# The shifted image's average from border sums ahead of the gathers, with all gathers and masks in one queue order

## The chip, the cores and the metric

One Trainium2 chip, 8 cores, each with two of the 16 images; no core needs another's data. The time of a run is that of the slowest core, in microseconds (us). Engines by the profile's names: PE (TensorE), DVE (VectorE), ACT (ScalarE), POOL (GpSimd), SP (the queue that issues plain DMAs).

## What is computed

x is 16 x 224 x 224 x 32, float32. Every layer adds something to x that starts from a group norm of x (16 groups of 2 channels, over the whole image):

```
x = x + shift(gn(x))     # dy, dx = int(clip(mean(gn(x)) @ W + b, 0, 28)); moves down and right, zeros come in
x = x + conv3x3(sign(gn(x)), sum of 4 sign(W)) + b
x = x + relu(spectral(gn(x)) + gn(x) @ W.T + b)   # a 32 x 32 block of modes, mixed by R
x = x + relu(spectral(gn(x)) + gn(x) @ W.T + b)
```

The sign needs the mean of the shifted sum x + shift(gn(x)), because that mean is the threshold of sign(gn(.)). The shift's distances need the mean and variance of x.

## The kernel before, in words

Each image lies in SBUF as 128 partitions (4 row lanes x 32 channels) by 56 lines of 224, cut into 14 units of 4 lines (896 elements a partition, 459 KB in all). `image[0]` and `image[1]` are the two images. Phases 0 and 1 are the convolution of image 0 and image 1, 2 and 3 the first spectral layer, 4 and 5 the second; unit u = 14 x phase + n. The main loop writes all work by hand in the order of u, on each engine; engines meet only at semaphores.

- **Shift.** DVE takes the statistics of image 0 (`means_0`, `take_mean`, `take_var`, `scales`, `wish`, `offsets`) and writes `start[0]`. POOL then issues 14 indirect gathers (`gather`, L353) into the 9 buffers of `moved`, each one unit shifted. DVE masks a strip of 28 columns of each (L910), and adds the tile to the image (`add_shifted`, L934; four line adds L929 in the first two units). Each add also sums its result, `center` (L941) adds the sums up, PE averages them (L429), and `centered` writes the threshold `m1`. Only then `signs` (L975) writes chunks of 8 lines. For image 1, POOL masks five of the tiles (L365, L367), and the adds lie in units 4 to 11 of phase 0.
- **Convolution.** PE: `conv_line` (L449, 6 matmuls) and `conv_edges` (L464, L470) of unit u, `turn` (L515, transposes) of unit u-1, `columns` (L527) of unit u-2. DVE adds the result to the image (`add`, L991), ACT copies what was turned and squares the image for the next norm. Edge lines go to other lanes by DMAs from SP.
- **Spectrum of image 0**, within phase 1: statistics (`means_of`), `turn_rows`, `take_rows`, `stationaries`, then 16 sets of `mix` matmuls (L584), each with 512 KB of R, in units 20 to 24. R goes through the six `ring` buffers, which the gathers use before; `load_r` on POOL loads set s+6 once set s is used (four more buffers serve later layers).
- **SP** loads image 0, then image 1; from the 11th unit of image 1 on, each load waits for a gather. ACT sums and squares image 1 unit by unit (L663) meanwhile and writes the convolution's matrices (`conv_matrices`, L692, L695).

## Time and profile before

| what | us |
|---|---|
| runs of the kernel before | 432.46, 432.97, 433.73 (median 432.97) |
| the profiled execution, its own time | 432.22 |
| its span, slowest core (core 5) | 430.7 |
| spans of the 8 cores | 424.5 to 430.7 |
| busy in the span: PE, DVE, ACT, POOL | 336.7, 266.2, 179.9, 87.0 |

The span runs from the first to the last instruction of the slowest core; the execution's own time is 1.5 us more. A timeline row gives when something starts and how long it runs; what stands in brackets is the idle time of the engine before it, and what ended it.

### The profile page before, as it was taken

The numbers are of one execution on the slowest core, as the hardware profiler recorded it, in microseconds if no ns is written. First come the engines' busy times: TensorE is split into PE (matmuls) and PEld (weight loads), VectorE is DVE, ScalarE is ACT, GpSimd is POOL, SyncE is SP. The second block draws the span as 40 slices with busy tenths as digits, with TensorE's granted clock in tenths as the row PEclk, the third lists the DMA queues.
The fourth block names the chain that finished last, engine by engine and source line by source line (L and its number), as shares of the span: only waits on it lengthen the run. The fifth ranks groups of instructions, "written<-read, shape, count | busy, mean of one in ns | idle before, by whom it ended". The sixth has DMA issues, their size and how long they took to land.

```text
span 430.7 us, 10121 instructions; the slowest of 8 cores (424.5 to 430.7 us)
## 1 busy us (share of the span) xinstructions
PE 336.7 (78%) x3688; PEld 202.8 (47%) x3688; DVE 266.2 (62%) x537; ACT 179.9 (42%) x360; POOL 87.0 (20%) x110
## 2 busy tenths in 40 slices
PE   0011003879889799999899999998999998989994
PEld 0011001445445455666556666665766664556452
DVE  2865697559996747647556436566335658467543
ACT  1009947258556446344366434446554432000000
POOL 9104820077700101321101003000203100200000
PEclk9999999699999889999999999999999999999999
DMA  7999998178802633986503627600726922793455
GB/s 180 317 312 325 308 296 233 26 206 246 236 2 68 218 78 86 287 269 231 196 1 89 209 81 195 215 2 3 237 57 191 271 117 85 230 363 132 170 225 204
DMA packets 21345, 77.51 MB, mean 180 GB/s; under 512 B 2864, under 2 KB 2992, under 8 KB 21296
## 3 DMA queue, kind: packets, MB, share of 16 engines
q0 software_dynamic: 11456, 46.41, 35.2%
q1 hardware_dynamic: 9840, 30.45, 21.3%
q8 instruction: 31, 0.51, 0.5%
q14 instruction: 18, 0.15, 0.1%
HBM read 60.73 MB, written 12.85 MB: 171 GB/s over the span
## 4 chain that ended last, share of the span: by engine, by line
PE 59%; DMA 13%; DVE 12%; issue 8%; POOL 2%; ACT 2%; SPq 2%; DVEq 1%; ACTq 0%; POOLq 0%
PE main L483 14%; PE turned L515 10%; PE side L584 6%; PE main L449 5%; DMA image<-in_x 5%; PE vps L527 5%; DMA ring<-in_R 5%; PE main L498 4%; PE side L568 3%; PE main L464 3%; PE side L561 3%; DMA ring<-in_x,start 3%; PE turned L483 2%; DVE stat L1053 2%; DVE image L991 2%
## 5 line engine op out<-in xcount | busy, mean ns | idle before, releaser
L703 ACT ACTIVATE tout<-turned 112x512 f32<-112x512 f32 x112 | 61.1, 594 | 118.5 <-PE turned L515 114.1
L483 PE MATMUL main<-image,wnorm 128*128 128x448 f32 x188 | 77.9, 552 | 0.1
L384 POOL DMA_DIRECT2D ring<-in_R x52 | 28.0, 541 | 210.1 <-PE side L584 167.8
L515 PE MATMUL turned<-slate,image 128*112 128x128 f32 x448 | 61.9, 283 | 4.4 <-DVE image L991 4.0
L663 ACT ACTIVATE junk<-image,nk 128x896 bf16<-128x896 f32 x56 | 58.0, 1038 | 2.5 <-DVE image L994 2.5
L515 PEld LDWEIGHTS turned<-slate,image 128*112 128x112 f32 x448 | 49.0, 136 | 19.0 <-issue 18.6
L483 PEld LDWEIGHTS main<-image,wnorm 128*128 128x128 f32 x188 | 33.7, 189 | 33.3 <-issue 33.2
L991 DVE SCALAR_TENSOR_TENSOR image<-main,cbias,image 128x896 f32<-128x896 f32 x28 | 32.0, 1144 | 17.5 <-PE main L470 13.6
L994 DVE SCALAR_TENSOR_TENSOR image<-main,image 128x896 f32<-128x896 f32 x28 | 30.0, 1087 | 18.3 <-PE main L498 15.4
L527 PE MATMUL vps<-tout,slate 112*32 112x128 f32 x896 | 35.7, 277 | 0.5 <-ACT tout L703 0.5
L353 POOL DMA_INDIRECT ring<-in_x,start x19 | 22.5, 1187 | 59.1 <-DVE start L899 54.7
L584 PE MATMUL side<-ring,stat 128*32 128x128 f32 x736 | 28.6, 276 | 4.7 <-DVEq L1066 4.0
L449 PE MATMUL main<-conv_in,cfull 128*128 128x448 bf16 x120 | 28.8, 382 | 2.1 <-DVE conv_in L975 2.1
L1000 DVE SCALAR_TENSOR_TENSOR image<-main,image 128x896 f32<-128x896 f32 x19 | 20.3, 1087 | 16.0 <-PE main L498 10.4
L527 PEld LDWEIGHTS vps<-tout,slate 112*32 112x32 f32 x896 | 22.7, 109 | 7.6 <-issue 7.5
L663 ACT ACTIVATE junk<-image 128x896 bf16<-128x896 f32 x14 | 13.1, 936 | 31.4 <-DMA image<-in_x 31.4
L584 PEld LDWEIGHTS side<-ring,stat 128*32 128x32 f32 x736 | 18.6, 109 | 13.3 <-issue 13.3
L422 PE MATMUL side<-mv,searly 128*128 128x1 f32 x4 | 0.9, 296 | 30.4 <-DVEq L833 29.4
L1074 DVE TENSOR_TENSOR wide<-side,slate 128x512 f32<-128x512 f32 x14 | 9.6, 688 | 24.1 <-PE side L584 24.1
L429 PE MATMUL side<-sm,searly 128*128 128x1 f32 x4 | 0.9, 298 | 28.3 <-DVE sm L941 28.3
L830 DVE BATCH_NORM_STATS2 mixed<-image 128x6 f32<-128x448 f32 x28 | 16.1, 619 | 10.7 <-DMA image<-in_x 10.6
L934 DVE SCALAR_TENSOR_TENSOR image<-ring,lin,image 128x896 f32<-128x896 f32 x17 | 19.4, 1145 | 0.0
(175 smaller groups left out, 513.3 us busy)
## 6 DMA issues: line engine op xcount, KB each, us to landing
ring<-in_R POOLq DMA_DIRECT2D x52, 512.0 KB, 6.1
image<-in_x SPq DMA_DIRECT2D x28, 448.0 KB, 13.0
out<-image SPq DMA_DIRECT2D x28, 448.0 KB, 2.9
conv_in<-in_R POOLq DMA_DIRECT2D x12, 512.0 KB, 9.7
conv_in<-conv_in SPq DMA_DIRECT2D x20, 114.0 KB
shared<-shared SPq DMA_DIRECT2D x8, 114.0 KB
slate<-in_late SPq DMA_DIRECT2D x1, 660.0 KB, 6.8
shared<-in_L_conv_W SPq DMA_DIRECT2D x1, 576.0 KB, 18.3
```

The lines of the kernel that those rows point to most:

```text
L353: pool.indirect_dma_start(out=moved[at % SHIFT_RING], out_offset=None, in_=x_gather, in_offset=bass.IndirectOffsetOnAxis(ap=start[b][:, 0: ...
L384: nc.gpsimd.dma_start(rbuf[slot], ins["R"][k // 2, :, s]).then_inc(r_in[slot], 16)
L449: nc.tensor.matmul(banks[:, h, 0:PAIR], cfull[:, tap, :], sign_line(c, UL * n + 2 * h, tap), start=(tap == 0), stop=False, skip_group_chec ...
L483: nc.tensor.matmul(banks[:, h, 0:PAIR], wnorm[b][:], image[b][:, first:first + PAIR], start=True, stop=False, skip_group_check=True)
L515: last = nc.tensor.transpose(turned[0:HALF, h, P * l:P * (l + 1)], image[b][:, first:first + HALF], con["k_ident"])
L527: last = nc.tensor.matmul(vps[32 * l:32 * l + 32, P * g:P * (g + 1)], con["k_dctj"][:, h, :], tout[u % TOUT][:, h, P * l:P * (l + 1)], sta ...
L584: last = nc.tensor.matmul(to[32 * g:32 * g + 32, P * (s % 4):P * (s % 4 + 1)], stat[:, part, s, g, :], rset[r_slot(at)][:, g, part, :], st ...
L663: nc.scalar.activation(junk[taken[0] % 2][:], view, func, accum_out=total, **scale_bias).then_inc(junk_done, 1)
L703: nc.scalar.activation(tout[u % TOUT][:, h, :], turned[0:HALF, h, :], ACT.Copy).then_inc(a_copied, 1)
L991: nc.vector.scalar_tensor_tensor(out=here, in0=banks, scalar=cbias[b][:], in1=here, op0=ALU.add, op1=ALU.add, accum_out=csum[ph][:, n:n + ...
L994: nc.vector.scalar_tensor_tensor(out=here, in0=banks, scalar=0.0, in1=here, op0=ALU.max, op1=ALU.add, accum_out=csum[ph][:, n:n + 1]).then ...
L1000: nc.vector.scalar_tensor_tensor(out=here, in0=banks, scalar=0.0, in1=here, op0=ALU.max, op1=ALU.add).then_inc(main_added, 1)
```

## The change

- **Average without the gathers.** The mean of x + shift(gn(x)) is worked out from x's own mean, less the rows and columns that the shift pushes out of the image. `last_rows` and `last_cols` sum those borders as the image comes in, `outside` (DVE, about 12 small instructions) picks what counts once dy and dx are known and gives PE the sum. `add_shifted` keeps no sums, and `center` is gone. `signs` of chunk c waits for the tiles of its own lines alone.
- **POOL masks.** All tiles but the first two of each image are masked on POOL, one multiply each; the mean that was subtracted is now put into the image by `bias_strip` (DVE) and by ACT's `lower_strip` for the first two units. Tiles go in the order of the units, into 11 buffers (two new ones); from tile 22 on only these two are used, so that R can have the ring.
- **Order.** One add of a tile per unit, five tiles ahead of the convolution (`TILES_AHEAD`), for both images in one sequence of 28. R's sets 0 to 5 are issued after gather 21; all others stand behind the last mask.
- **Image 1.** PE sums its first 8 units (`sum_x1`), ACT squares 10 ahead of the convolution and the rest in units 0 to 3, ACT issues its last 6 loads and the `late` constants. Its chain of averages runs one step per unit from `CHAIN_AT` = 4 on (units 4 to 8).
- The variance of the spectrum of image 0 moves from unit 16 to unit 17. The scratch for POOL's DMA descriptors is set to 8192 bytes.

```diff
-SHIFT_UNITS = tuple(range(2, 8)) + (0, 1) + tuple(range(8, UNITS))
-ROW_TILES = (6, 7)
-POOL_MASKS = (3, 5, 9, 11, 13)
-MASK_LAG = 3
+SHIFT_TILES = NB * UNITS
+ROW_UNITS = 2
 R_ALIAS = 4
-SHIFT_RING = RING + 3
-MATRICES_AFTER = 8
-X1_AHEAD = 10
-LOWER_AT = 2
+MOVED = 11
+LAST_MOVED = 2
+X_ORDER = (12, 13) + tuple(range(12))
+X1_AHEAD = 8
+X1_SQUARES_AHEAD = 10
...
+CHAIN_AT = 4
...
+TILES_AHEAD = 5
+LAST_ROWS = MAXOFF // QG
+TAIL = LINES - LAST_ROWS
...
-        moved = [t[:, 0:UN] for t in ring]
+        moved = [t[:, 0:UN] for t in ring[0:5]]
         moved += [masked[:, 0:UN]] + [ubuf[0][:, t, :, :].rearrange("p r c -> p (r c)")[:, 0:UN] for t in range(2)]
+        moved += [ring[5][:, 0:UN]] + [sb(f"moved{i}", [P, UN])[:, :] for i in range(2)]
...
+        def moved_slot(at):
+            return at % MOVED if at < 2 * MOVED else MOVED - LAST_MOVED + (at - 2 * MOVED) % LAST_MOVED
...
+            for n in X_ORDER:
                 load_x(0, n)
-            for n in range(UNITS):
-                if n == 3:
-                    sp.dma_start(wraw, ins["L1_conv_W"].rearrange("p (m t c) -> p m t c", m=4, c=C)).then_inc(w_in, 16)
-                if n >= X1_AHEAD:
-                    sp.wait_ge(gathered[n % SHIFT_RING], 16 * (n // SHIFT_RING + 1))
+            sp.dma_start(wraw, ins["L1_conv_W"].rearrange("p (m t c) -> p m t c", m=4, c=C)).then_inc(w_in, 16)
+            for n in X_ORDER[0:X1_AHEAD]:
                 load_x(1, n)
-            sp.dma_start(packed["late"][:], ins["late"]).then_inc(late_in, 16)
...
+            def gather(at):
+                before = moved_before(at)
+                if before is not None:
+                    pool.wait_ge(shift_added, before + 1)
...
+            def mask_strip(at):
+                pool.wait_ge(gathered[moved_slot(at)], 16 * moved_gathers(at))
+                strip = moved[moved_slot(at)].rearrange("p (l q) -> p l q", q=SIZE)[:, :, 0:MAXOFF]
+                nc.gpsimd.tensor_tensor(strip, strip, cm[at // UNITS][:].unsqueeze(1).to_broadcast([P, UL, MAXOFF]),
                                         ALU.mult).then_inc(strip_masked, 1)
...
-                elif at < SETS:
-                    pool.wait_ge(main_full, UNITS + max(1, s))
+                elif at < RING:
+                    pool.wait_ge(shift_added, 1 + max(a for a in range(SHIFT_TILES) if moved_slot(a) == (s if s < 5 else 8)))
...
-            for j in range(UNITS):
-                gather(0, j)
+            for at in range(UNITS):
+                gather(at)
+                if at - 2 >= ROW_UNITS:
+                    mask_strip(at - 2)
+            mask_strip(UNITS - 2)
+            mask_strip(UNITS - 1)
             pool.wait_ge(start_ready, 2)
-            for j in range(UNITS + MASK_LAG):
-                if j < UNITS:
-                    gather(1, j)
-                if j - MASK_LAG in POOL_MASKS:
-                    mask_strip(j - MASK_LAG)
+            for at in range(UNITS, SHIFT_TILES):
+                gather(at)
+                if UNITS + ROW_UNITS <= at - 2 < 2 * MOVED - 3:
+                    mask_strip(at - 2)
+                if at == 2 * MOVED - 1:
+                    mask_strip(at - 2)
+                    mask_strip(at - 1)
+                    for s in range(RING):
+                        load_r(0, s)
+                if at > 2 * MOVED - 1:
+                    mask_strip(at - 1)
+            mask_strip(SHIFT_TILES - 1)
             for k in range(4):
-                for s in range(SETS):
+                for s in range(RING if k == 0 else 0, SETS):
                     load_r(k, s)
...
+            def sum_x1(i):
+                pe.wait_ge(x_in[1][X_ORDER[i]], 16)
+                for h in range(2):
+                    first = UN * X_ORDER[i] + PAIR * h
+                    last = nc.tensor.matmul(vps[:, 0:PAIR], con["k_ident"], image[1][:, first:first + PAIR],
+                                            start=(i == 0 and h == 0), stop=(i == X1_AHEAD - 1 and h == 1),
+                                            skip_group_check=True)
...
+            shift_average(0, 0)
+            shift_average(0, 1)
+            sum_x1(0)
+            sum_x1(1)
+            shift_average(0, 2)
+            sum_x1(2)
+            sum_x1(3)
+            conv_bias()
+            sum_x1(4)
+            sum_x1(5)
+            shift_average(0, 3)
+            sum_x1(6)
+            sum_x1(7)
...
+                    if CHAIN_AT < u <= CHAIN_AT + 4:
+                        shift_average(1, u - CHAIN_AT - 1)
...
+            guess_x1()
+            for i in range(X1_SQUARES_AHEAD):
+                square_x1(i)
+                if i == 0:
                     root(0)
-                    act.wait_ge(nx_ready, 1)
-                take(cols, ACT.Square, {"bias": nx[:]}, xsq[:, n:n + 1])
-                if n == 1:
+                if i == LOWER_AFTER:
                     lower_strip(0)
                     lower_rows(0, 0)
+                    load_x1(8)
                     lower_rows(0, 1)
-                if n == MATRICES_AFTER:
+                    load_x1(9)
+                if i == MATRICES_AFTER:
                     conv_matrices()
-            root(1)
+                    load_x1(10)
+                    nc.scalar.dma_start(packed["late"][:], ins["late"]).then_inc(late_in, 16)
+                    load_x1(11)
+                    copy_x1_sums()
+            load_x1(12)
+            load_x1(13)
...
+            def last_rows(b):
+                for n in (12, 13):
+                    dve.wait_ge(x_in[b][n], 16)
+                nc.vector.tensor_reduce(lastrow[b], image[b][:, SIZE * TAIL:].rearrange("p (l q) -> p l q", q=SIZE), AX.X, ALU.add)
...
+            def bias_strip(b):
+                first = UL * ROW_UNITS
+                strip = image[b][:, SIZE * first:].rearrange("p (l q) -> p l q", q=SIZE)[:, :, 0:MAXOFF]
+                nc.vector.tensor_tensor(strip, strip, colbias[b][:].unsqueeze(1).to_broadcast([P, LINES - first, MAXOFF]),
+                                        ALU.add).then_inc(strip_biased, 1)
...
+            def outside(b):
+                wish_y, wish_x = sm[:, 12:13], sm[:, 13:14]
...
+                nc.vector.scalar_tensor_tensor(out=lastcol[b], in0=last.to_broadcast([P, parts, MAXOFF]), scalar=wish_x,
+                                               in1=lastcol[b], op0=ALU.is_le, op1=ALU.mult, accum_out=sm[:, 32:33])
+                link(nc.vector.scalar_tensor_tensor(out=corner, in0=last.to_broadcast([P, LAST_ROWS, MAXOFF]), scalar=wish_x,
+                                                    in1=tail, op0=ALU.is_le, op1=ALU.mult))
...
+                link(nc.vector.tensor_reduce(sm[:, 40:40 + LAST_ROWS], corner, AX.X, ALU.add))
+                link(nc.vector.tensor_tensor(lastrow[b], lastrow[b], sm[:, 40:40 + LAST_ROWS], ALU.subtract))
+                link(nc.vector.scalar_tensor_tensor(out=lastrow[b], in0=con["k_lastr"], scalar=wish_y, in1=lastrow[b],
+                                                    op0=ALU.is_le, op1=ALU.mult, accum_out=sm[:, 33:34]))
...
+                nc.vector.scalar_tensor_tensor(out=sm[:, 8:9], in0=sm[:, 32:33], scalar=sm[:, 33:34], in1=sm[:, 35:36],
+                                               op0=ALU.add, op1=ALU.add).then_inc(mean_in, 1)
...
+            def add_shifted(at):
+                b, n = divmod(at, UNITS)
+                if n < ROW_UNITS:
...
+                    dve.wait_ge(strip_masked, masks_done(at))
...
-                link(nc.vector.tensor_scalar(m1[b][:], side[:, 0:1], 1.0 / NPIX, None, ALU.mult))
+                link(nc.vector.scalar_tensor_tensor(out=m1[b][:], in0=side[:, 0:1], scalar=sm[:, 39:40], in1=sm[:, 38:39],
+                                                    op0=ALU.mult, op1=ALU.add))
...
+                dve.wait_ge(shift_added, UNITS * b + min(2 * ch + 3, UNITS))
...
-            guess_1()
+            weight_signs()
             take_var(use_shift(0, 1))
+            weight_halves()
             scales(0)
+            weight_sums()
             wish(0)
             offsets(0)
-            conv_weights()
-            for j in range(UNITS):
-                add_shifted(0, j)
-                if j == 0:
-                    conv_bias()
-            center(0)
+            weight_taps()
+            outside(0)
+            conv_bias()
+            add_shifted(0)
             centered(0)
+            conv_biases(0)
             dve.wait_ge(cleared, 1)
+            bias_strip(0)
+            add_shifted(1)
+            add_shifted(2)
             signs(0)
-            conv_biases(0)
+            add_shifted(3)
+            add_shifted(4)
             signs(1)
-            signs(2)
-            means_1()
-            take_mean(use_shift(1, 0), 2)
...
+                    if u % 2 == 1 and u + TILES_AHEAD < SHIFT_TILES:
+                        add_shifted(u + TILES_AHEAD)
+                    add(ph, s)
+                    if u == CHAIN_AT - 1:
+                        last_rows(1)
+                    if u == CHAIN_AT:
+                        last_cols(middle[:, 0, :], 1, 2)
+                        means_1()
+                    if u == CHAIN_AT + 1:
+                        take_mean(use_shift(1, 0), 2)
+                    if u == CHAIN_AT + 2:
                         take_var(use_shift(1, 1))
-                    if u == 1:
+                    if u == CHAIN_AT + 3:
                         wish(1)
                         offsets(1)
-                    add(ph, s)
-                    if u == 0:
+                    if u == CHAIN_AT + 4:
+                        centered(1)
+                        conv_biases(1)
+                        bias_strip(1)
+                    if u % 2 == 0 and u + TILES_AHEAD < SHIFT_TILES:
+                        add_shifted(u + TILES_AHEAD)
+                    if u == CHAIN_AT + 2:
                         scales(1)
+                    if u == CHAIN_AT + 3:
+                        outside(1)
...
-                        take_var(use_spec(0, VAR))
                         turn_rows(0, 1)
                     if u == UNITS + 3:
+                        take_var(use_spec(0, VAR))
                         layer_scales(0)
...
-                    if s % 2 == 1 and s // 2 + CSLOTS < CHUNKS:
-                        signs(CHUNKS * ph + s // 2 + CSLOTS)
-                    if ph == 0:
-                        for j in range(*SHIFT_TILES.get(s, (0,))):
-                            add_shifted(1, j)
-                        if s == CENTER_AT - 1:
-                            center(1)
-                        if s == CENTER_AT:
-                            centered(1)
-                            signs(CHUNKS)
-                            conv_biases(1)
-                        if s == UNITS - 1:
-                            signs(CHUNKS + 1)
-                            signs(CHUNKS + 2)
+                    if u % 2 == 1 and u // 2 + 2 < 2 * CHUNKS:
+                        signs(u // 2 + 2)
```

DVE before the first signs, in the kernel before (the last of 14 tiles, the sum, the threshold, the first chunk):

```order
L910 SCALAR_TENSOR_TENSOR ring<-ring,nmean,cm 128x4x28
L934 SCALAR_TENSOR_TENSOR image,addsum<-ring,lin,image 128x896 x2
L941 TENSOR_REDUCE sm<-addsum 128x1
L946 TENSOR_SCALAR m_0<-side 128x1
L975 TENSOR_SCALAR conv_in<-image,m_0 128x8x224
```

The same place after the change (`image<-ring,rowlin` are tiles 0 and 1, L1085 the threshold, L1025 `bias_strip`, L1116 `signs`):

```order
L923 COPY bias<-side 128x1
L1059 SCALAR_TENSOR_TENSOR ring<-ring,nmean,cm 128x4x28
L1072 SCALAR_TENSOR_TENSOR image<-ring,rowlin,image 128x224 x4
L1085 SCALAR_TENSOR_TENSOR m_0<-side,sm 128x1
L1091 TENSOR_TENSOR cbias<-bias,nbias 128x1
L1092 SCALAR_TENSOR_TENSOR nk<-m_0,cbias 128x1
L1025 TENSOR_TENSOR image<-image,colbias 128x48x28
L1059 SCALAR_TENSOR_TENSOR ring<-ring,nmean,cm 128x4x28
L1072 SCALAR_TENSOR_TENSOR image<-ring,rowlin,image 128x224 x4
L1078 SCALAR_TENSOR_TENSOR image<-ring,lin,image 128x896
L1116 TENSOR_SCALAR conv_in<-image,m_0 128x8x224
```

The first chunk of signs stood behind 14 tiles and now stands behind three.

POOL before, from the last gather to the loads of R (L384):

```order
L353 DMA ring<-in_x,start 128x896
L365 TENSOR_SCALAR ubuf<-ubuf,nmean 128x4x28
L367 TENSOR_TENSOR ubuf<-ubuf,cm 128x4x28
L365 TENSOR_SCALAR ring<-ring,nmean 128x4x28
L367 TENSOR_TENSOR ring<-ring,cm 128x4x28
L384 DMA ring<-in_R 128x1024 x22
```

POOL after, from the gather of tile 26 on (L387 gathers, L396 masks, L413 loads of R):

```order
L387 DMA moved<-in_x,start 128x896
L396 TENSOR_TENSOR moved<-moved,cm 128x4x28
L387 DMA moved<-in_x,start 128x896
L396 TENSOR_TENSOR moved<-moved,cm 128x4x28 x2
L413 DMA ring<-in_R 128x1024 x16
```

R's sets 0 to 5 stand 12 rows earlier, ahead of gather 22. Set 6 of the first layer and all later ones stand behind the masks of tiles 26 and 27; before, set 6 stood right behind set 5.

DVE after, units 19 to 21 (the first L1078 is tile 24; L1132 is `add` of units 19, 20 and 21; L1116 signs; L1078 x2 are tiles 25 and 26; at the end the first mixed group):

```order
L1078 SCALAR_TENSOR_TENSOR image<-moved,lin,image 128x896
L1132 SCALAR_TENSOR_TENSOR image,csum<-main,cbias,image 128x896
L1206 TENSOR_TENSOR wbrow<-side,slate 1x32
L1116 TENSOR_SCALAR shared<-image,m_1 128x10x224
L1132 SCALAR_TENSOR_TENSOR image,csum<-main,cbias,image 128x896
L1078 SCALAR_TENSOR_TENSOR image<-moved,lin,image 128x896 x2
L1132 SCALAR_TENSOR_TENSOR image,csum<-main,cbias,image 128x896
L1215 TENSOR_TENSOR wide<-side,slate 128x512
L1220 TENSOR_REDUCE mixed<-wide 128x128
```

Before, no tile stood in these units. Tile 25 now stands behind the add of unit 20, and POOL's gather of tile 27 waits for it, since it uses the same buffer.

## Rows read from the trace of the kernel before

**Rows 1.** The page, its first line: span and slowest core.
```profile
span 430.7 us, 10121 instructions; the slowest of 8 cores (424.5 to 430.7 us)
```

**Rows 2.** Chain that ended last, 50 to 75 us: start, length, what.
```profile
55.30 10.77 DMA ring<-in_x,start
66.13 5.51 DMA image<-in_x
```

**Rows 3.** Timeline of DVE: start us, length us, operation, [idle before].
```profile
45.19 0.34 DVE L910 SCALAR_TENSOR_TENSOR ring<-ring,nmean,cm 128x112 f32<-128x112 f32 x1 [4.63 <-DMA ring<-in_x,start]
...
46.85 1.15 DVE L934 SCALAR_TENSOR_TENSOR image<-ring,lin,image 128x896 f32<-128x896 f32 x1
...
56.05 0.45 DVE L929 SCALAR_TENSOR_TENSOR image<-wide,rowlin,image 128x224 f32<-128x224 f32 x1
...
70.16 1.40 DVE L975 TENSOR_SCALAR conv_in<-image,m 128x1792 bf16<-128x1792 f32 x2 [0.27 <-DVE m L946]
...
74.94 0.17 DVE L843 TENSOR_REDUCE sm<-xsum 128x1 f32<-128x14 f32 x1 [0.41 <-ACT junk L663]
75.21 0.17 DVE L844 TENSOR_REDUCE sm<-xsq 128x1 f32<-128x14 f32 x1
```

**Rows 4.** Timeline of PE, the first convolution.
```profile
71.71 4.12 PE L449 MATMUL main<-conv_in,cfull 128*128 128x448 bf16 x12 [2.08 <-DVE conv_in L975]
...
88.50 1.33 PE L449 MATMUL main<-conv_in,cfull 128*128 128x448 bf16 x6
...
100.27 1.09 PE L515 MATMUL turned<-slate,image 128*112 128x128 f32 x8
...
103.80 1.09 PE L515 MATMUL turned<-slate,image 128*112 128x128 f32 x8
...
131.91 0.35 PE L470 MATMUL main<-conv_in,cedge 32*32 32x448 bf16 x2
```

**Rows 5.** Stretches: busy time by engine, granted clock, DMA share, GB/s.
```profile
29.00:37.00 8.00, 2.09 (x8) 1.92 (x8) 3.86 (x26) 5.45 (x10) 0.00 (x0) 1.00 0.96 315
...
144.00:154.00 10.00, 8.12 (x70) 4.81 (x70) 6.85 (x14) 3.22 (x7) 1.06 (x2) 0.66 0.55 188
170.00:190.00 20.00, 19.92 (x360) 12.53 (x356) 11.36 (x18) 8.80 (x17) 5.78 (x10) 1.00 0.93 287
```

**Rows 6.** Timeline of POOL; last row from the view of line L353.
```profile
37.43 1.15 POOL L353 DMA_INDIRECT ring<-in_x,start  x1 [25.16 <-DVE start L899]
...
98.84 1.37 POOL L367 TENSOR_TENSOR ubuf<-ubuf,cm 128x112 f32<-128x112 f32 x1
...
113.49 0.42 POOL L367 TENSOR_TENSOR ring<-ring,cm 128x112 f32<-128x112 f32 x1
114.22 1.23 POOL L353 DMA_INDIRECT ring<-in_x,start  x1 [0.30 <-DMA ubuf<-in_x,start]
...
118.86 0.56 POOL L365 TENSOR_SCALAR ring<-ring,nmean 128x112 f32<-128x112 f32 x1 [1.98 <-DMA ring<-in_x,start]
...
L353 POOL DMA_INDIRECT ring<-in_x,start x19: 952/1045/2067, 37.4 to 114.2; - x19
```

**Rows 7.** Timeline of ACT, 34 to 60 us.
```profile
34.75 1.03 ACT L663 ACTIVATE junk<-image,nx 128x896 bf16<-128x896 f32 x1
...
53.75 0.44 ACT L692 ACTIVATE cfull<-shared 32x96 bf16<-32x96 f32 x2
...
58.57 1.16 ACT L695 ACTIVATE cedge<-shared 32x96 bf16<-32x96 f32 x4
```

**Rows 8.** Waits of PE, 68 to 133 us: total, times, longest.
```profile
PE main L470 <- issue: 1.4, 4, 0.4
```

**Rows 9.** Timelines of POOL, DVE and PE around the R loads.
```profile
168.75 0.53 POOL L384 DMA_DIRECT2D ring<-in_R  x1 [9.64 <-PE side L584]
...
168.73 1.15 DVE L991 SCALAR_TENSOR_TENSOR image<-main,cbias,image 128x896 f32<-128x896 f32 x1
...
191.64 0.64 PE L584 MATMUL side<-ring,stat 128*32 128x128 f32 x16 [0.61 <-DMA ring<-in_R]
```

216 lines of the change are left out of this document (125 added, 91 removed).

## The prediction

> **What bounds the kernel now.** First the span and the profiled execution's own time: 430.7 us [rows 1] and 432.2. Then the chain of work that ended last: until about 72 us it holds no PE work worth naming but transfers, among them the gathers of image 0 and the loads of image 1 behind them [rows 2]. The timeline of DVE shows why: tiles arrive from 45.19 on, but the first signs start at 70.16, behind all 14 tiles [rows 3]. PE does its first convolution at 71.71; when nothing holds it, one unit takes 3.53 (from the transposes at 100.27 to those at 103.80), and the last edge matmuls of phase 0 end at 132.26 [rows 4]. From then on PE is the bound; in 170 to 190 it is busy 19.92 of 20 while the DMA engines run at 0.93 [rows 5], and the wait for R before the last set is 0.61 [rows 9]. So R is barely in time, and the start is where time can be had.
>
> **Part 1, the start of the convolution.** The border sums lie where DVE waits for image 0 anyway. But the root on ACT now stands behind a first square (1.03 [rows 7]), the raw weights stand ahead of image 1, and weight sums fill DVE's waits: I take 1.3 for all, bounds 0 and 2.5. The first gather, at 37.43 before [rows 6], goes out at 38.7. It landed after 7.8 then (37.43 to 45.19 [rows 3, 6]) with 10 loads of image 1 in the queue, and after 4.6 in a quiet stretch (114.22 to 118.86 [rows 6]). Now 8 loads stand ahead. I take 6.8, so 45.5. DVE then needs: tile 0 1.9 (0.34 and four of 0.45, less overlap), threshold and biases 0.9, `bias_strip` 1.6 (1,344 elements at 1.15 for 896), tile 1 1.9, tile 2 1.1, signs 1.4 [rows 3]: 8.8, which gives 54.3. `conv_matrices` took 53.75 to 59.73 on ACT [rows 7]; eight squares, the lowering of two units and the issue of two loads ahead of it put its end near 53; the other four loads and the late constants that ACT now issues stand behind it, and the constants are wanted at the first transposes, near 62. Convolution 54.3 instead of 71.71: **-17.4**, bounds -19.6 (gather after 4.6) to -14 (matrices 3 late).
>
> **Part 2, phase 0.** Before, 71.71 to 132.26 is 60.6. After: twelve matmuls 4.1 and edges 2.0; the next two units at half the speed, 6.6 (PE comes out of idleness as before, where 12 matmuls took 4.12, and later 6 took 1.33 [rows 4]); 11 units of 3.53, 38.8. Image 1's chain now stands in units 3 to 8 on DVE: 41 small instructions at 0.22 (linked ones stand 0.27 apart, others overlap [rows 3]) and 3,584 elements of border and strip at 1.07 for 896, in all 13.3. DVE's steady work per unit is add 1.15, tile 1.1, half a chunk of signs 0.7: 2.95 against 3.53, spare 3.5 in six units, and PE stands 1.3 of lateness before its transposes wait. That leaves 8.5 of waits. Issue stalls as before, 1.4 [rows 8]. Sum 61.4: **+0.8**, bounds -7 (the chain hides) to +7. POOL's 28 tiles are ahead of need here: a gather with its gap 1.25, a mask 0.42 to 1.37 [rows 6], so about 2.2 a tile against 3.53. PE's 16 summing matmuls and ACT's squares lie in idle time ahead of 54; if that cover went, ACT's part would push the matrices, as bounded above.
>
> **Part 3, phase 1 to the add of unit 20.** Before 132.26 to 169.88 (168.73 and 1.15 [rows 9]), 37.6. Six tiles (19 to 24) of 1.1 are new on DVE, 6.6; DVE is busy only 6.85 of 10 in 144 to 154, where PE waits and the clock stands at 0.66 [rows 5]. A variance step moved by a unit takes one of PE's waits away there and puts a short one on DVE. I take a third of the tiles: **+2.1**, bounds -2 to +6.6.
>
> **Part 4, R.** Queued behind the last gather and masks on POOL are the loads of R from set 6 on; PE waits for them in order, and with it the adds and all after. Before, load 6 was issued at 168.75, and the last set ran at 191.64 [rows 9]: 21.8 after the add of unit 20 ended. After: tile 25 1.1, issue of gather 27 and its landing 4.9, mask 0.7, hand-over 0.3, so load 6 starts 7.0 after that add. It lands 5.0 later (nearest row: a gather's 4.6 [rows 6]), and nine more sets of 0.524 MB follow at 300 GB/s (287 and 315 are the rows [rows 5]), 15.8. The last set lands at 27.8 instead of 21.8. **+5.9**, bounds 0 and +9 (landing 7.8, mask 1.37). R's sets 0 to 5 come earlier than before and gain nothing, since set 6 is what PE then waits for. The descriptor scratch costs nothing by my reading: six and more gathers were under way at once without longer gaps; bounds 0 and 1.
>
> Here a page was weighed. The rate is 287 to 315 GB/s in all loaded stretches [rows 5]. The Trainium skill, DMA: Bandwidth & Descriptors, section Anatomy of one DMA, fits a POOL DMA as 2.0 us plus bytes / 436e9; by that a set would land after 3.2 and nine more take 10.8, and Part 4 would be about -1. The trace disagrees with it here.
>
> **Sum.** -17.4 + 0.8 + 2.1 + 5.9 = -8.6. 432.2 - 8.6 = 423.6 for an execution like the profiled one. That one lies 0.75 under the median of the runs, so **424.4**.
>
> **Rivals.**
> - *R is hidden.* If DVE reaches tile 25 early, or PE is late for other reasons, set 6 waits for nobody. For it: before, PE waited 0.61 for R in all. Against it: the order on POOL. Part 4 goes: 418.5; with an early first gather 416.3.
> - *POOL is slow.* Gathers took up to 2.07 and masks up to 1.37 while DVE ran, against 0.95 and 0.42 [rows 6]. With the upper rows five gathers and a mask before tile 2 take 5 longer, of which 2 show beyond DVE's own work, and Part 4 takes 1.5 more; DVE's tiles in units 9 to 11, right behind the second `start`, wait 1. Sum 4.5: 429. The Trainium skill, GPSIMD Engine Reference, section Key points, says that GpSimd shares its SBUF interfaces with VectorE and contends with instructions of two SBUF inputs. DVE's tile adds are such, and this change puts 24 masks beside them. The spread in rows 6 agrees.
> - *Slower: two buffers for the last six tiles.* Each pair of tiles makes one round: landing, a second issue 1.25, mask 0.7, adds 1.1. With landings of 4.6 to 7.8 [rows 3, 6] a round is 7.7 to 10.9, and two units take 10.7 (37.6 for seven). Three rounds must each be 2.9 over to eat the gain of 8.6: that is a landing from 10.6 on, as when they stand behind R's six sets. At 12 us each it is 437. Against it: five of those sets are issued as soon as tiles 11 to 15 are added, some four units before gather 22 goes out, and only the sixth stands close ahead of it.
> - *It does not do what it says.* If `conv_matrices` or the edges' DMA hold the first unit until 70, the start gains nothing: 433. Against it: the ends near 53 and 54 worked out above, with 16 us to spare.
>
> **How the numbers follow.** 0.3% is about what a measurement here tells from no change. My sum 0.52 (own range 420 to 428.5); R hidden 0.17 (414 to 420); slow POOL 0.15 (428.5 to 431.5); no gain 0.05; slower 0.11. The range is 414 to 432: from the early gather with R hidden to nearly no gain. Faster 0.84, same 0.05, slower 0.11.
>
> **What would show it.** In the changed profile: first convolution matmul near 54 (Part 1); the last edge matmuls of phase 0 near 116 with PE waits of some 8 in units 5 to 10, put down to DVE's statistics (Part 2); the add of unit 20 ending near 155 (Part 3); the load of set 6 about 7 us later, and a wait of PE for R near 5 before set 6, with shorter ones up to set 15 (Part 4); POOL's idle time before that load put down to a gather. The prediction is wrong if the first signs come after 60, if no wait for R shows, or if DVE's tiles 22 to 27 wait for masks longer than 3 us each.

## The result: 1.5% slower, where 2% faster was forecast

The changed kernel takes 438.88 us (median of 4 runs, 437.07 to 441.44), the kernel before 432.72 in the same job; the ratio is 1.0152, 95% interval 1.0114 to 1.0189. Forecast were 424.4 us and 414 to 432. The profiled execution took 437.07 us.

First the span, and then the starts. Columns of a timeline: start, duration, engine, line, what, and in brackets the idle time ahead and what ended it.

```profile
span 435.4 us, 10205 instructions; the slowest of 8 cores (427.3 to 435.4 us)
```

```profile
38.32 0.16 DVE L1003 TENSOR_TENSOR sm<-side,searly 128x2 f32<-128x2 f32 x1 [2.33 <-PE side L467]
...
40.00 0.16 DVE L1016 TENSOR_TENSOR start<-sm 128x1 int32<-128x1 f32 x1
...
50.85 0.33 DVE L1059 SCALAR_TENSOR_TENSOR ring<-ring,nmean,cm 128x112 f32<-128x112 f32 x1 [6.26 <-DMA ring<-in_x,start]
...
58.84 1.57 DVE L1116 TENSOR_SCALAR conv_in<-image,m 128x1792 bf16<-128x1792 f32 x2
```

VectorE waited 2.33 us for PE before it could work out `start[0]`, at 40.00, and 6.26 us for the first gather (45.19 was that tile's time before [rows 3]). Signs start at 58.84 instead of 70.16. PE was late because two steps of `sum_x1` (L636) stand in its queue ahead of the step of the wish average (L467) that VectorE waits for:

```profile
32.54 5.36 PE L636 MATMUL vps<-image,searly 128*128 128x448 f32 x8
37.83 0.38 PE L467 MATMUL side<-wsc,ones 32*128 32x2 f32 x2
```

Then the issues of ScalarE, GpSimd and SyncE, and what PE did after them:

```profile
40.90 0.38 ACTq L742 DMA_DIRECT2D image<-in_x  x1
41.49 0.33 ACTq L742 DMA_DIRECT2D image<-in_x  x1
```

```profile
41.08 1.14 POOL L387 DMA_INDIRECT ring<-in_x,start  x1 [28.80 <-DVE start L1016]
...
54.45 0.99 POOL L396 TENSOR_TENSOR ring<-ring,cm 128x112 f32<-128x112 f32 x1 [7.04 <-DMA ring<-in_x,start]
```

```profile
60.49 0.59 SPq L360 DMA_DIRECT2D conv_in<-conv_in  x1
61.12 0.59 SPq L361 DMA_DIRECT2D conv_in<-conv_in  x1
```

```profile
60.55 4.18 PE L489 MATMUL main<-conv_in,cfull 128*128 128x448 bf16 x12 [11.58 <-DVE conv_in L1116]
69.42 0.55 PE L504 MATMUL main<-conv_in,cedge 32*32 32x448 bf16 x2 [4.70 <-DMA conv_in<-conv_in]
```

Convolution starts at 60.55, 11.2 us earlier than the 71.71 of [rows 4], not 17.4. Twelve matmuls end at 64.73, but the edge matmuls can't start until 69.42: the copy of edge lines that SyncE issued at 60.49 and 61.12 is late. The first add of a convolution is then at 70.91 (79.60 before). In the kernel before, the same copy was issued from here on:

```profile
71.64 0.59 SPq L322 DMA_DIRECT2D conv_in<-conv_in  x1
```

The first edge matmuls followed at 77.31, right behind another step of PE, so that copy took 5.7 us at most, against 8.9 now. What the DMA engines did in 55 to 62 in the changed kernel (columns: stretch, length, busy time and count on PE, PEld, DVE, ACT, POOL, granted clock, DMA share, GB/s):

```profile
55.00:62.00 7.00, 1.45 (x5) 0.58 (x6) 6.72 (x11) 2.07 (x4) 5.80 (x6) 0.50 0.99 318
```

They are full, and the clock stands at 0.50 (1.2 GHz) behind PE's idleness of 11.58 us.

Where the rest went is best read from the start of the add (L991 before, L1132 after) of each unit:

| start of the add of unit | 0 | 4 | 9 | 14 | 20 | 22 | 23 | 27 |
|---|---|---|---|---|---|---|---|---|
| before | 79.6 | 97.2 | 118.9 | 138.5 | 168.7 | 178.0 | 182.9 | 203.1 |
| after | 70.9 | 84.2 | 112.4 | 132.4 | 166.8 | 177.8 | 189.3 | 209.1 |
| earlier by | 8.7 | 13.0 | 6.5 | 6.1 | 1.9 | 0.2 | -6.4 | -5.9 |

13 us ahead at unit 4, 6 us behind at unit 27; from there on both need about the same (227.6 and 226.3 us to the end of the span). There are three losses: units 4 to 9, units 14 to 22, and unit 23. In the first, PE stands in the chain of image 1:

```profile
104.96 0.46 PE L469 MATMUL side<-sm,searly 128*128 128x1 f32 x2 [3.78 <-DVE sm L1051]
...
105.28 1.93 PE L555 MATMUL turned<-searly,image 128*112 128x128 f32 x8
```

In the second, VectorE has tiles to add that it had behind it before. By line, in the 45.6 us from unit 14 to unit 22 (columns: line, engine, what, count | busy us, mean ns | idle before, and what ended it):

```profile
L1132 DVE SCALAR_TENSOR_TENSOR image<-main,cbias,image 128x896 f32<-128x896 f32 x9 | 10.3, 1146 | 4.5 <-PE main L510 4.5
L1078 DVE SCALAR_TENSOR_TENSOR image<-moved,lin,image 128x896 f32<-128x896 f32 x7 | 8.0, 1136 | 2.3 <-POOL moved L396 2.3
...
L1078 DVE SCALAR_TENSOR_TENSOR image<-ring,lin,image 128x896 f32<-128x896 f32 x1 | 1.1, 1150 | 0.0
```

Eight tile adds of 1.14 us; none of them is there before. In the third, the wait for R; GpSimd issues its load 6 only behind the last mask, 7.1 us after the add of unit 20 ended at 167.97:

```profile
169.82 0.98 POOL L387 DMA_INDIRECT moved<-in_x,start  x1 [2.63 <-DMA moved<-in_x,start]
170.83 0.43 POOL L396 TENSOR_TENSOR moved<-moved,cm 128x112 f32<-128x112 f32 x1
174.53 0.43 POOL L396 TENSOR_TENSOR moved<-moved,cm 128x112 f32<-128x112 f32 x1 [3.27 <-DMA moved<-in_x,start]
175.04 4.01 POOL L413 DMA_DIRECT2D ring<-in_R  x6
182.46 0.53 POOL L413 DMA_DIRECT2D ring<-in_R  x1 [3.40 <-PE side L626]
```

PE's waits in 100 to 215 (who waited for whom: total, times, longest):

```profile
PE side L626 <- DMA ring<-in_R: 3.8, 2, 3.2
PE side L469 <- DVE sm L1051: 3.8, 1, 3.8
PE side L591 <- DVEq L971: 3.0, 1, 3.0
```

### The profile page after: what moved, and what is told of

Read it like the earlier page. It is cut to its first block, busy times and chain, and to the rows that moved or that the text cites. A ratio compares the mean times of both kernels' runs of the same rounds, so it can differ in the third digit from the quotient of the medians.

```text
span 435.4 us, 10205 instructions; the slowest of 8 cores (427.3 to 435.4 us)
## 1 busy us (share of the span) xinstructions
PE 352.9 (81%) x3720; PEld 212.2 (49%) x3720; DVE 275.7 (63%) x511; ACT 172.0 (40%) x349; POOL 92.9 (21%) x124
## 4 chain that ended last, share of the span: by engine, by line
PE 51%; DVE 20%; DMA 14%; issue 9%; SPq 2%; ACT 2%; DVEq 1%; POOL 0%; ACTq 0%; POOLq 0%
PE main L523 14%; PE turned L555 8%; PE side L626 6%; DMA conv_in<-conv_in 5%; DMA image<-in_x 4%; PE main L538 4%; PE vps L569 4%; DVE image L1132 3%; PE turned L523 3%; PE side L603 3%; DVE image L1078 3%; PE side L610 3%; DMA ring<-in_x,start 2%; DVE stat L1194 2%; SPq L352 2%
## 5 line engine op out<-in xcount | busy, mean ns | idle before, releaser
L789 ACT ACTIVATE tout<-turned 112x512 f32<-112x512 f32 x112 | 61.1, 594 | 135.8 <-PE turned L555 135.5
L413 POOL DMA_DIRECT2D ring<-in_R x52 | 28.4, 550 | 173.8 <-PE side L626 157.8
L555 PE MATMUL turned<-searly,image 128*112 128x128 f32 x448 | 63.6, 287 | 1.4 <-DVE image L1132 1.4
L555 PEld LDWEIGHTS turned<-searly,image 128*112 128x112 f32 x448 | 50.4, 138 | 14.6 <-issue 14.2
L523 PEld LDWEIGHTS main<-image,wnorm 128*128 128x128 f32 x188 | 33.8, 190 | 32.9 <-issue 32.8
L1132 DVE SCALAR_TENSOR_TENSOR image<-main,cbias,image 128x896 f32<-128x896 f32 x28 | 32.0, 1144 | 17.1 <-PE main L510 16.7
L626 PE MATMUL side<-ring,stat 128*32 128x128 f32 x736 | 30.8, 290 | 9.4 <-DVEq L1207 5.0
L489 PE MATMUL main<-conv_in,cfull 128*128 128x448 bf16 x120 | 28.4, 377 | 11.6 <-DVE conv_in L1116 11.6
L569 PE MATMUL vps<-tout,slate 112*32 112x128 f32 x896 | 37.0, 284 | 0.5 <-ACT tout L789 0.5
L626 PEld LDWEIGHTS side<-ring,stat 128*32 128x32 f32 x736 | 20.1, 115 | 18.5 <-issue 18.3
L387 POOL DMA_INDIRECT ring<-in_x,start x12 | 14.2, 1186 | 48.6 <-DVE start L1016 46.3
L489 PEld LDWEIGHTS main<-conv_in,cfull 128*128 128x128 bf16 x120 | 11.2, 103 | 26.7 <-issue 19.9
L504 PE MATMUL main<-conv_in,cedge 32*32 32x448 bf16 x120 | 15.6, 373 | 6.1 <-DMA conv_in<-conv_in 6.1
L1220 DVE TENSOR_REDUCE mixed<-wide 128x128 f32<-128x512 f32 x16 | 16.7, 1044 | 3.5 <-DVE wide L1215 3.5
## 6 DMA issues: line engine op xcount, KB each, us to landing
image<-in_x ACTq DMA_DIRECT2D x6, 448.0 KB, 12.6
conv_in<-conv_in SPq DMA_DIRECT2D x20, 114.0 KB, 4.7
shared<-shared SPq DMA_DIRECT2D x8, 114.0 KB
```

The costliest lines, as they stand in the source:

```text
L413: nc.gpsimd.dma_start(rbuf[slot], ins["R"][k // 2, :, s]).then_inc(r_in[slot], 16)
L489: nc.tensor.matmul(banks[:, h, 0:PAIR], cfull[:, tap, :], sign_line(c, UL * n + 2 * h, tap), start=(tap == 0), stop=False, skip_group_chec ...
L523: nc.tensor.matmul(banks[:, h, 0:PAIR], wnorm[b][:], image[b][:, first:first + PAIR], start=True, stop=False, skip_group_check=True)
L555: last = nc.tensor.transpose(turned[0:HALF, h, P * l:P * (l + 1)], image[b][:, first:first + HALF], con["k_ident"])
L569: last = nc.tensor.matmul(vps[32 * l:32 * l + 32, P * g:P * (g + 1)], con["k_dctj"][:, h, :], tout[u % TOUT][:, h, P * l:P * (l + 1)], sta ...
L626: last = nc.tensor.matmul(to[32 * g:32 * g + 32, P * (s % 4):P * (s % 4 + 1)], stat[:, part, s, g, :], rset[r_slot(at)][:, g, part, :], st ...
```

## The experiments

The theories: **A**, the first gather and the first edge copy stand among other transfers; **B**, R stands behind the last gather and mask; **C**, PE's sums of image 1 hold back the wish average; **D**, against all of them: VectorE has more to do in units 4 to 22 than it has time. Each kernel is the changed one with the edit shown. Starts of adds in us; the ratio is to the kernel before.

| run | u0 | u3 | u9 | u14 | u20 | u22 | u23 | u27 | ratio (95%) |
|---|---|---|---|---|---|---|---|---|---|
| before | 79.6 | 92.3 | 118.9 | 138.5 | 168.7 | 178.0 | 182.9 | 203.1 | 1 |
| after | 70.9 | 80.1 | 112.4 | 132.4 | 166.8 | 177.8 | 189.3 | 209.1 | 1.0152 (1.0114-1.0189) |
| e1 | 70.0 | 79.5 | 112.1 | 132.1 | 164.5 | 177.1 | 188.6 | 207.8 | 1.0100 (1.0044-1.0157) |
| e2 | 70.5 | 80.0 | 112.3 | 133.5 | 167.5 | 178.4 | 187.0 | 206.4 | 1.0052 (1.0012-1.0092) |
| e3 | 72.1 | 81.3 | 113.8 | 132.7 | 165.3 | 176.2 | 187.7 | 208.6 | 1.0110 (1.0050-1.0170) |
| e4 | 65.6 | 82.6 | 115.0 | 135.7 | 168.2 | 179.2 | 193.1 | 212.9 | 1.0142 (1.0087-1.0196) |
| e5 | 72.3 | 81.5 | 114.0 | 136.1 | 168.5 | 179.4 | 192.2 | 211.5 | 1.0147 (1.0061-1.0232) |
| e6 | 70.5 | 79.7 | 112.0 | 132.3 | 161.0 | 170.3 | 184.2 | 205.2 | 1.0023 (0.9982-1.0064) |
| e7 | 69.9 | 79.1 | 107.8 | 128.0 | 162.4 | 173.3 | 185.2 | 205.2 | 1.0058 (1.0017-1.0099) |
| e8 | 61.7 | 76.2 | 108.6 | 129.3 | 161.7 | 172.7 | 184.6 | 206.0 | 1.0073 (1.0039-1.0106) |
| e9 | 64.3 | 74.0 | 108.1 | 129.3 | 164.2 | 175.2 | 187.3 | 208.6 | 1.0095 (1.0061-1.0129) |
| e10 | 62.1 | 76.2 | 109.2 | 129.1 | 161.7 | 172.6 | 183.5 | 203.7 | 0.9972 (0.9939-1.0005) |
| e11 | 60.4 | 73.8 | 106.8 | 126.5 | 159.3 | 170.4 | 176.4 | 200.2 | 0.9979 (0.9952-1.0005) |
| e12 | 61.3 | 75.3 | 109.6 | 129.0 | 161.6 | 172.5 | 178.6 | 201.1 | 0.9992 (0.9959-1.0024) |

A row is one profiled execution's slowest core, and a step between two units varies by 1 to 2 us without an edit there (unit 17 to 18 takes 7.6 in after and 6.0 in e3, 7.5 in e7). The slowest core is the one to which such things happened, so what an edit does to a step is read better from all eight cores of the same execution. These are medians over them: the start of the add of unit 0, the steps between starts of adds, and the time from the issue of the first edge copy to the first edge matmuls (an upper bound for the copy where PE was still busy as it landed: in the kernel before, and on some cores of e8, e10, e11 and e12).

| run | u0 | 0 to 3 | 3 to 9 | 9 to 14 | 14 to 22 | 22 to 23 | 23 to 27 | copy |
|---|---|---|---|---|---|---|---|---|
| before | 78.7 | 11.1 | 26.0 | 19.7 | 36.7 | 5.0 | 20.1 | 5.9 |
| after | 70.8 | 9.3 | 32.5 | 19.8 | 43.4 | 10.8 | 19.3 | 10.0 |
| e1 | 66.8 | 9.2 | 32.5 | 19.5 | 43.3 | 11.1 | 19.2 | 9.7 |
| e2 | 70.4 | 9.2 | 32.5 | 19.7 | 43.3 | 6.6 | 19.5 | 9.6 |
| e3 | 70.6 | 9.2 | 32.5 | 19.3 | 43.5 | 10.8 | 19.7 | 9.8 |
| e4 | 65.0 | 10.7 | 33.8 | 20.1 | 43.3 | 10.4 | 19.2 | 9.1 |
| e5 | 68.7 | 9.2 | 32.5 | 19.8 | 43.3 | 10.9 | 19.6 | 9.3 |
| e6 | 69.7 | 9.2 | 32.5 | 20.1 | 38.1 | 12.6 | 19.5 | 9.6 |
| e7 | 69.6 | 9.4 | 28.6 | 19.0 | 43.5 | 10.2 | 19.2 | 9.2 |
| e8 | 61.2 | 13.7 | 32.8 | 20.0 | 43.4 | 10.7 | 20.5 | 4.9 |
| e9 | 63.1 | 9.1 | 35.6 | 19.9 | 43.3 | 10.2 | 20.7 | 7.0 |
| e10 | 61.6 | 14.1 | 32.7 | 19.5 | 43.5 | 6.0 | 20.2 | 5.6 |
| e11 | 60.9 | 13.4 | 32.8 | 19.1 | 42.7 | 6.0 | 21.6 | 4.9 |
| e12 | 61.1 | 13.8 | 34.0 | 19.6 | 42.5 | 6.0 | 22.3 | 4.8 |

The three losses show here too: 6.5 us in units 3 to 9, 6.7 in 14 to 22, 5.8 in 22 to 23. The last one spreads over the cores of the changed kernel's execution from 7.7 to 13.7, the start of unit 0 from 67.2 to 71.5; the steps 3 to 9 and 14 to 22 agree there within 0.7 and 2.0.

**e1: the sums behind the wish average.**

```diff
+            shift_average(0, 2)
             sum_x1(0)
             sum_x1(1)
-            shift_average(0, 2)
```

> TensorE's first two summing steps of image 1 stand behind the wish average instead of ahead of it; nothing else changes. If the sums delay the root's offsets (theory C), DVE's 2.33 us wait for the average in front of the wish disappears: start(0) goes from 40.0 to about 37.7 us and the first gather from 41.1 to 38.8. How much of it reaches the first addition is open: the two loads of ScalarE stand at fixed places (40.9 and 41.5), so the gather also gets ahead of them. C alone: first addition 70.9 to 68.6, whole kernel 438.9 to about 436.6. Rival A (the full DMA queues set the first addition): the first addition moves by less than 1 us, and the kernel by less than 1. Rival D (VectorE bound in units 4 to 13): whatever the start gains is kept through unit 13, as everything behind it moves along.

```profile
38.55 1.14 POOL L387 DMA_INDIRECT ring<-in_x,start  x1 [26.27 <-DVE start L1016]
```

```profile
58.43 4.64 PE L489 MATMUL main<-conv_in,cfull 128*128 128x448 bf16 x12 [7.89 <-DVE conv_in L1116]
68.54 0.56 PE L504 MATMUL main<-conv_in,cedge 32*32 32x448 bf16 x2 [5.47 <-DMA conv_in<-conv_in]
```

The gather goes out at 38.55, 2.5 us earlier: C holds for `start`. On this core, the slowest, the convolution starts 2.1 us earlier and the edges only 0.9, since their copy, issued 2.1 us earlier too, takes 10.2 us instead of 8.9. It is no measure of the edit: over the eight cores the first add comes 4.0 us earlier (66.8 instead of 70.8), with a copy as long as in the changed kernel's (9.7 and 10.0), and 3.7 of it are left at unit 9. So C holds for the first add as well, and rival A's "less than 1 us" fails; that the copy stays as long is A's, and is no reason against C. The gain is kept through unit 13, as D has it. In the kernel's time the interval overlaps that of the changed kernel.

**e4: ScalarE's loads of image 1 later.**

```diff
-                    load_x1(8)
...
-                    load_x1(9)
...
-                    load_x1(10)
+                    load_x1(8)
...
-                    load_x1(11)
+                    load_x1(9)
...
-            load_x1(12)
-            load_x1(13)
+            act.wait_ge(edge_full[0], 32)
+            for i in range(10, UNITS):
+                load_x1(i)
```

> ScalarE issues its loads of image 1 later: two (8 and 9) behind the matrices at 47 us instead of at 40.9 and 41.5, and the four last (10 to 13) once the edge copy of the first chunk has landed instead of at 47.4 to 52.2 us; the pack of late constants stays at 48. Theory A (the first gather and the first edge copy stand in full queues): the first gather lands in 7.8 us or less instead of 9.7 (as in the kernel before, where nothing but its fellows was behind it), and the first edge copy in 3 to 5 us instead of 8.2; the first addition starts at 64 to 67 instead of 70.9 us. The kernel then goes from 438.9 to 434 to 436. Rival: the gathers that GpSimd has in flight are what fills the queues; then the copy still takes 6 us or more and the first addition moves by 1 to 2 us, those of the first signs alone.

```profile
45.34 0.34 DVE L1058 SCALAR_TENSOR_TENSOR ring<-ring,nmean,cm 128x112 f32<-128x112 f32 x1 [0.73 <-DMA ring<-in_x,start]
```

```profile
54.52 0.59 SPq L360 DMA_DIRECT2D conv_in<-conv_in  x1
```

```profile
64.08 0.55 PE L504 MATMUL main<-conv_in,cedge 32*32 32x448 bf16 x2 [5.45 <-DMA conv_in<-conv_in]
...
76.28 1.92 PE L555 MATMUL turned<-searly,image 128*112 128x128 f32 x8 [5.91 <-ACT tout L789]
```

The gather was issued at 41.09, at the same time as in the changed kernel, and landed by 45.3 instead of 50.8: 5.5 us of its 9.7 were the two loads that ScalarE issued beside it. Over the eight cores the landing takes 4.2 to 4.6 us in e4, and 5.9 to 10.2, median 8.9, in the changed kernel. The packets say the same. By queue (q10 is ScalarE's, q0 GpSimd's; columns: packets, MB, share of 16 engines), first the changed kernel in 43 to 45 us and in 45 to 47, then e4 in 43 to 45:

```profile
q10 hardware_dynamic: 126, 0.43, 77.7%
...
q10 hardware_dynamic: 148, 0.45, 81.2%
q0 software_dynamic: 20, 0.14, 33.8%
```

```profile
q0 software_dynamic: 75, 0.42, 63.2%
```

In the changed kernel ScalarE's two loads (0.88 MB) have the engines nearly to themselves until 47, with no packet of GpSimd's before 45; in e4 GpSimd moves 0.42 MB by then. The edge copy still takes 9.6 us (54.52 to 64.08) where 3 to 5 were expected, so the rival is right on that: gathers 5 and 6 and the loads still under way are enough. It is wrong on the first add, which moves by 5.3 us (5.8 in the median) and not by 1 to 2. And the held loads come back on this core: ScalarE waits 7.23 us in front of the square of the eleventh unit, its copy of what was turned stands behind, and PE's transposes wait 5.91. Unit 3 is 2.4 us later than in the changed kernel; in the median it is 4.5 earlier, but the kernel's time is that of the slowest core, and it stays at 438.7 where 434 to 436 were expected.

**e8: paced.** e1 and e4 together, ScalarE's late squares two each in units 2 and 3, and a hold on GpSimd:

```diff
             for at in range(UNITS):
+                if at == 7:
+                    pool.wait_ge(edge_full[0], 32)
                 gather(at)
...
-                if u + X1_SQUARES_AHEAD < UNITS:
-                    square_x1(u + X1_SQUARES_AHEAD)
+                for i in {2: (10, 11), 3: (12, 13)}.get(u, ()):
+                    square_x1(i)
```

> As the run in which ScalarE's loads of image 1 were issued later (its first copy of edges still took 9.5 us and ScalarE stood 7 us in front of its square of the late load, with TensorE's turn behind it), with three more edits: TensorE's first sums of image 1 behind the wish average; ScalarE squares the four late units two each in units 2 and 3; GpSimd holds gather 7 and all behind it until the edges of the first chunk have landed. Theory A in its stronger form (all that is queued counts, gathers as well as loads): the first edge copy takes 4 to 6 us, the first addition starts at 58 to 61 us (70.9 in the changed kernel, 65.6 in that run), unit 3 at 70 to 74, and the kernel is at 430 to 434. Rival (the total volume of transfers up to unit 3 sets it, in whatever order): unit 3's addition is at 78 or later, and the kernel within 2 us of 438.9.

```profile
54.80 0.59 SPq L360 DMA_DIRECT2D conv_in<-conv_in  x1
```

```profile
54.87 4.64 PE L491 MATMUL main<-conv_in,cfull 128*128 128x448 bf16 x12 [4.56 <-DVE conv_in L1117]
60.74 0.36 PE L506 MATMUL main<-conv_in,cedge 32*32 32x448 bf16 x2 [1.24 <-DMA conv_in<-conv_in]
```

The first matmul is at 54.87, where the prediction had it (54.3), the edge copy takes 5.9 us and PE waits 1.24 for it; first add 61.7, 17.9 us ahead of before. So the start that was forecast can be had. But unit 3 is at 76.2: VectorE waits 3.35 and 1.41 us there for the tiles of the held gathers. Of 9.2 us gained at unit 0 over the changed kernel, 3.8 are left at unit 9 and 3.1 at unit 27. In the median it is 9.6, 4.9 and 3.6. The ratio goes to 1.0073, above the 430 to 434 us expected.

**e9: without the hold.** The two added lines of `if at == 7` are gone again.

> The paced run (1.0073 of the kernel before, first addition at 61.7 us, first edge copy 5.3 us) without its hold: GpSimd issues gather 7 and those behind it as soon as their turn comes. Theory A in its stronger form (gathers in the queue delay the edge copy as loads do): the edge copy takes 7 to 9 us again, the first addition starts at 63 to 65 us, but gathers 7 and 8 are not late, so unit 3 starts at 74 to 77 us; the kernel within 2 us of the paced run's 434.9. Rival (only ScalarE's loads mattered): first copy 5 us, first addition at 62, unit 3 at 72.

Copy 7.9 us (54.97 to 62.82), first add 64.3, unit 3 at 74.0: all three as theory A has them. In the median they are 7.0, 63.1 and 72.5, the first two at A's lower bounds, the third near the rival's 72; the copy's 7.0 differs from e8's 4.9 by the gathers from the eighth on alone, and from e1's 9.7 by what ScalarE issues and when. So both count: loads and gathers in flight. But unit 9 is at 108.1 against 108.6. What is held back is asked for later, and by unit 9 the two orders come to the same.

**e2: three R loads ahead of the last mask.**

```diff
+            for s in range(RING, RING + 3):
+                load_r(0, s)
             mask_strip(SHIFT_TILES - 1)
             for k in range(4):
-                for s in range(RING if k == 0 else 0, SETS):
+                for s in range(RING + 3 if k == 0 else 0, SETS):
```

> GpSimd issues the R loads 6, 7 and 8 ahead of the mask of tile 27 and behind the mask of tile 26; the last six fall behind it as before. Theory B (R stands behind the last gather and its mask): load 6 is issued at about 171.3 instead of 175.0 us, sets 6 and 7 land some 3.7 us earlier, the addition of unit 23 starts at 185.6 instead of 189.3, and the kernel goes from 438.9 to about 435.5. Rival D (DVE with the masks and tiles of units 20 to 22 bounds this stretch): the loads are earlier, but the mask of tile 27 may be later by up to 1.6 us (three issues of 0.53) and its addition with it; the kernel stays within 1 us of 438.9.

```profile
170.50 0.98 POOL L387 DMA_INDIRECT moved<-in_x,start  x1 [2.63 <-DMA moved<-in_x,start]
171.51 0.43 POOL L396 TENSOR_TENSOR moved<-moved,cm 128x112 f32<-128x112 f32 x1
171.87 1.68 POOL L413 DMA_DIRECT2D ring<-in_R  x3
177.19 1.13 POOL L396 TENSOR_TENSOR moved<-moved,cm 128x112 f32<-128x112 f32 x1 [3.64 <-DMA moved<-in_x,start]
```

Load 6 goes out at 171.87, 0.36 us behind the start of the mask before it; unit 22 to 23 takes 8.6 us instead of 11.6 (6.6 instead of 10.8 in the median), and unit 27 is 2.7 us earlier. The mask of tile 27 starts 2.7 us later and nobody waits for it. B holds, and D's objection doesn't.

**e3: the six first R loads spread.**

```diff
-                    for s in range(RING):
-                        load_r(0, s)
...
+                if 2 * MOVED <= at < 2 * MOVED + 3:
+                    load_r(0, 2 * (at - 2 * MOVED))
+                    load_r(0, 2 * (at - 2 * MOVED) + 1)
```

> The first six R loads no longer stand together in front of gather 22 (at 122.4 us, 0.3 us ahead of an edge copy) but two behind each of the gathers 22, 23 and 24 (138 to 150 us). Theory A (small edge copies take 8 us when the queues are full): the edge copy issued at 122.8 takes 3 us instead of 8.1, TensorE's edges of unit 14 no longer wait, the addition of unit 14 starts at about 128.5 instead of 132.5 us, and the kernel goes from 438.9 to 435 or to 437 if phase 1 takes some of it back. Rival D (VectorE is what bounds units 12 to 16, with 15.6 of 18 us busy from 132 to 150): unit 14 is earlier but the gain is gone by unit 19, and the kernel stays within 1 us.

The DMA engines are nearly empty (share 0.18 in 126 to 132, 1.01 in the changed kernel), and unit 14 starts 6.1 us behind unit 13, where it was 6.6; before, it was 6.1 too. I had misread a chain: the copy of 8.1 us runs beside 12 matmuls, a turn and the columns on PE, which waits for it this long only:

```profile
131.51 0.36 PE L504 MATMUL main<-conv_in,cedge 32*32 32x448 bf16 x2 [0.37 <-DMA conv_in<-conv_in]
```

A falls for unit 14, which was to start at 128.5 and starts at 132.7; that the kernel's 437.1 us lie near the 435 to 437 expected is luck. Units 20 and 22 are 1.5 us earlier in a kernel that started 1.2 us later, but that is the step from unit 17 to 18, which e1, e4 and e5 have at 6.0 to 6.2 us without an edit there: in the median units 14 to 22 take 43.5, as in the changed kernel (43.4).

**e5: the last average behind the turn and the columns.**

```diff
-                    if CHAIN_AT < u <= CHAIN_AT + 4:
+                    if CHAIN_AT < u < CHAIN_AT + 4:
                         shift_average(1, u - CHAIN_AT - 1)
...
                         columns(u - 2)
+                    if u == CHAIN_AT + 4:
+                        shift_average(1, 3)
```

> TensorE's step of image 1's last average (the one fed by the border sums) stands behind the turn and the columns of its unit instead of ahead of them. Theory D (VectorE bounds units 4 to 13): TensorE no longer sits idle 3.8 us in front of it, but VectorE is busy from 99 to 112 us all the same, so units 8 to 13 start their additions within 0.5 us of before and the kernel stays within 1 us of 438.9. Rival (TensorE's waits for the chain of averages are what these units lose): the additions from unit 9 on are 3 to 4 us earlier, and the kernel comes to 435 to 436.

This execution runs 1.4 us behind the changed kernel's at unit 0 and 1.5 behind it at unit 9: nothing is gained, though PE no longer stands idle 3.8 us ahead of its turn (it waits 2.2 behind the columns instead). In the median units 3 to 9 take 32.5 and 9 to 14 take 19.8, both as in the changed kernel; the 2.1 us that the row above loses in 9 to 14 are this core's alone. PE's 3.8 us were idle time of an engine that was not the bound. D holds in units 4 to 13.

**e7: no border sums of image 1.** `last_rows(1)`, the `last_cols` of the middle and the seven steps of `outside(1)` that mask and add are left out.

> Work left out: image 1's border sums (the last rows, the middle columns and seven steps that mask and add them, about 5.7 us of VectorE's time between units 3 and 8); its average then uses a stale number. Theory D: the additions from unit 5 on come forward by 3, from unit 9 on by 5 to 6 us, and hold that to unit 13; the kernel goes from 438.9 to 434 to 436 if phase 1 keeps most of it. Rival (these units wait for TensorE and for gathers): the additions of units 9 to 13 move by less than 2 us.

From unit 3 to unit 9: 28.7 us instead of 32.3, 3.6 less where 5 to 6 were expected. What was taken out is 5.2 us by the starts of its rows (1.7 for the last rows, 1.2 for the columns, 2.2 in `outside`), not 5.7. Beside the 1.0 by which this execution was earlier at unit 3, unit 20 keeps 3.4 and unit 27 2.8 of it. In the median 3.9 are gained by unit 9 and 4.7 by unit 14. The kernel gains 0.9% (1.0058): D again, with nearly all of what was taken out.

**e6: tiny adds.** The kernel leaves out 888 of the 896 elements in the additions of tiles 20 to 27.

```diff
-                    dst = image[b][:, UN * n:UN * (n + 1)]
+                    size = UN if at < 20 else 8
+                    dst = image[b][:, UN * n:UN * n + size]
...
-                        out=dst, in0=moved[moved_slot(at)], scalar=lin[b][:, 0:1], in1=dst, op0=ALU.mult, op1=ALU.add)
+                        out=dst, in0=moved[moved_slot(at)][:, 0:size], scalar=lin[b][:, 0:1], in1=dst, op0=ALU.mult, op1=ALU.add)
```

> Work left out: VectorE's additions of the tiles 20 to 27 of the shifted images touch 8 of their 896 elements; gathers, masks and all waits stay. Theory D (eight tile additions of 1.13 us that the kernel before had done ahead of unit 14 now stand in VectorE's chain of units 14 to 22): the additions of units 14 to 22 come forward by about 1 us each, together some 6 to 8 us by unit 22, and load 6 of R with them; the kernel goes from 438.9 to 431 to 434. Rival (the last gathers and their masks, in two buffers, set this stretch): only 1 to 2 us, since gather 27 still waits for the landing and the mask before it; the kernel stays over 436.

```profile
162.05 0.22 DVE L1079 SCALAR_TENSOR_TENSOR image<-moved,lin,image 128x8 f32<-128x8 f32 x1
164.59 0.23 DVE L1079 SCALAR_TENSOR_TENSOR image<-moved,lin,image 128x8 f32<-128x8 f32 x1 [2.31 <-POOL moved L396]
```

An add takes 0.22 instead of 1.14; seven of these tiles are added between units 14 and 22, 6.4 us less. On the two slowest cores the stretch takes 38.0 instead of 45.3, but 1.6 of that is again the step from unit 17 to 18; in the median it is 38.1 instead of 43.4, so 5.3 of the 6.4 come back in time. The wait for the mask (2.31) stands as it was. Unit 27 keeps 3.9: from unit 22 on R is late again. 1.0023.

**e10 and e11: the repairs together.** e10 is e8 with the edits of e3 and e2. e11 is e10, but has the R loads 6 and 7 ahead of the mask of tile 26 and of gather 27, and load 8 behind it:

```diff
             for at in range(UNITS, SHIFT_TILES):
+                if at == SHIFT_TILES - 1:
+                    load_r(0, RING)
+                    load_r(0, RING + 1)
+                    mask_strip(at - 1)
                 gather(at)
...
+                if at == SHIFT_TILES - 1:
+                    load_r(0, RING + 2)
```

> The paced run, with the six first R loads two behind each of the gathers 22 to 24, and the R loads 6, 7 and 8 ahead of the last mask. If theories A and B add up, the paced run's 1.0073 of the kernel before goes down by 2 to 4 us: 0.998 to 1.003. Rival (the parts overlap: whatever comes earlier is given back at the next wait of phase 1): 1.005 or more.

> As the one with the R loads 6, 7, 8 ahead of the last mask, but with loads 6 and 7 ahead of the mask of tile 26 and of gather 27 too, and load 8 right behind gather 27. Theory B: load 6 can be issued as soon as TensorE has used set 0, some 2 us behind the addition of unit 20 instead of 5, so sets 6 and 7 land 1 to 3 us earlier and unit 23 gains as much: 0.5 to 2 us better than that kernel. Rival D: the mask of tile 26, and with it the additions of tile 26 and unit 21, are up to 2 us later and take the gain back.

```profile
159.60 0.59 POOL L413 DMA_DIRECT2D ring<-in_R  x1
162.37 0.55 POOL L413 DMA_DIRECT2D ring<-in_R  x1 [2.19 <-PE side L635]
...
163.54 1.04 POOL L387 DMA_INDIRECT moved<-in_x,start  x1 [0.17 <-issue]
```

```profile
176.36 1.15 DVE L1140 SCALAR_TENSOR_TENSOR image<-main,cbias,image 128x896 f32<-128x896 f32 x1 [1.88 <-PE main L519]
```

e10 is 1.8% better than the changed kernel (1.0152 / 0.9972, each against the kernel before of its own job) and 0.3% better than before, with an interval that still holds 1 (0.9939 to 1.0005). In e11 load 6 goes out 0.3 us after unit 20's add has started, and unit 23 follows unit 22 after 6.0 us instead of 10.9 on the slowest cores (6.0 in both medians); 3.7 of the 5.0 are given back by unit 27, and the ratio is the same. No run shows what takes them back. The parts add up nearly (the three ratios of e8, e3 and e2 promise 2.2%, e10 has 1.8), but no kernel here is shown to beat the one before.

**e12: the strip's bias on GpSimd.** e11, but `bias_strip(1)` leaves VectorE, and image 1's first masked tile waits for it; behind gather 18 stands:

```diff
+                if at == UNITS + 4:
+                    pool.wait_ge(masks_ready, NB)
...
+                    nc.gpsimd.tensor_tensor(strip, strip,
+                                            colbias[1][:].unsqueeze(1).to_broadcast([P, LINES - first, MAXOFF]),
+                                            ALU.add).then_inc(strip_biased, 1)
```

> As the run before it, with the bias on the left strip of image 1's rows (1.55 us of VectorE in unit 8) done by GpSimd behind gather 18. Theory D: units 9 to 13 start their additions 1 to 1.5 us earlier and the kernel gains about 1 us. Rival: GpSimd takes 5 us or more for 1344 elements a partition (0.42 us for 112 in a mask), its masks of tiles 16 to 18 come later, VectorE waits for them, and the kernel is the same or 1 to 3 us slower.

```profile
104.11 3.26 POOL L439 TENSOR_TENSOR image<-image,colbias 128x1344 f32<-128x1344 f32 x1
```

```profile
DVE image L1095 <- POOL ubuf L396: 3.3, 2, 2.8
```

GpSimd needs 3.26 us, less than feared, but unit 8 to 9 takes 8.2 us instead of 6.5 (7.9 in the median): the tiles behind it come later, and VectorE's longest wait for one is 2.8 us (1.3 in e11). The rival holds.

## Why the prediction was wrong, step by step

The prediction's own points, measured:

| stretch | forecast | measured | missed by |
|---|---|---|---|
| Part 1, first convolution matmul (from 71.71) | -17.4 | -11.2 (60.55) | 6.2 |
| Part 2, from there to the last edges of phase 0 | +0.8 | +4.6 (65.13 for 60.55) | 3.8 |
| Part 3, to the end of the add of unit 20 | +2.1 | +4.7 (42.3 for 37.6) | 2.6 |
| Part 4, to unit 27 | +5.9 | +7.8 (42.2 for 34.4) | 1.9 |
| sum | -8.6 | +5.9 | 14.5 |

(The last edge matmuls end at 125.68; the rest of the kernel is 1.2 faster, which leaves the 4.7 between the spans. Two terms on record are off by 0.1: a third of 6.6 is 2.2, and 27.8 less 21.8 is 6.0. The slowest core of the kernel before, to which the table compares, was itself late in units 14 to 20, which took 30.2 us there and 27.5 in the median; by medians the changed kernel needs 5.0 more in these units and not 4.2, so Part 3 was missed by somewhat more.)

- **Part 1 failed, by size**, and it is the largest miss, 6.2 of 14.5. The first gather was to go out at 38.7 and went at 41.08 (2.4): I put PE's sums of image 1 among what lies in idle time, but they stand in PE's queue ahead of the wish average, and e1 gets it out at 38.55. It was to land after 6.8 us and took 9.7 (2.9): I counted the 8 loads issued ahead of it and not the two that ScalarE issues at the same moment; e4 makes it land after 4.2, outside my lower bound of 4.6. The rest, 0.9, is VectorE and the hand-over between the first tile and the convolution, 9.7 for 8.8. The bounds, -19.6 to -14, had no case for either. With both mended, in e8, the convolution starts at 54.87, so the other terms of Part 1 were about right.
- **Part 2 failed by size too**, within its bounds. It has the edge matmuls behind the twelve "edges 2.0", as if their copy were free; that copy took 8.9 us and PE stood 4.7. The rival *it does not do what it says* named this copy, but only as something that holds the unit until 70 as before, with 16 us to spare. The copy can go out only once the signs are written, near 54 by the forecast, so only its own time could be spared; that unit's add started at 70.91. The waits of the chain were 8.5 in the forecast, and PE waited 6.6 (3.8, 1.6, 1.0 and 0.2) for VectorE's steps: near in size and right in nature, and e5 and e7 show VectorE as the bound.
- **Part 3 failed by size**, within its bounds: it took a third of the tiles' time. It measured 4.7, two thirds of the 6.6 that the tiles take, and e6 shows that in the whole stretch they count nearly in full: seven adds shortened by 6.4 us in all make units 14 to 22 shorter by 5.3 in the median. The spare time that I saw in 144 to 154 [rows 5] is, as I read it now, in short waits of linked steps, not in pieces that a tile fits into; no run tests that.
- **Part 4 had the mechanism right**: load 6 was to start 7.0 us after the add of unit 20 and started 7.1 after. The landing, 5.0 forecast, was 6.7 in the chain of work (175.63 to 182.31), and from the add of unit 20 to that of unit 27 it is 7.8 instead of 5.9. The rival *R is hidden* is refuted by the wait of PE and by e2.
- **The rivals.** *POOL is slow* is half right: the mask of tile 2 came at 54.45, but because its gather was late. The round of the two buffers (gather 27 to mask 27 4.7 us) never came near its point of 10.6. The slower side came about in none of the ways I had priced; it came by the start being worth two thirds of what I put on it (11.2 of 17.4), while every later term was some 2 to 4 us dearer, all in one direction. What the forecast lacked was a case in which the same error, a shared DMA queue or a VectorE without spare, enters several terms. The three signs that were to show the prediction wrong were too loose: the first signs came at 58.84 and not after 60, waits for R did show, and DVE's longest wait for a mask among the last tiles was 2.3 us.

The Trainium skill, DMA: Bandwidth & Descriptors, section Queues, rings and completion order, says that each DMA engine takes turns between the queues that hold work for it, a whole packet at a time. By that a copy of few packets shares with the others and isn't put behind all of them. For the edge copy the runs agree in that its time follows what else is in flight: 8.9, 10.2, 9.6 and 7.9 us (after, e1, e4, e9) with GpSimd's and ScalarE's transfers in flight, 5.9, 6.7, 5.1 and 5.3 (e8, e10, e11, e12) with the gathers from the eighth on held back, and at most 5.7 in the kernel before (71.64 to 77.31), when the gathers were done. No run shows the turns themselves. The first gather doesn't fit an even turn: until 45 us one queue moved 126 packets and the other none, and in the next 2 us it was 148 to 20. Why, no run shows.

## What to carry to other kernels

Work that is moved earlier arrives in the busiest stretch of the DMA queues, and a small copy on the critical path then costs what the queues hold, not what it weighs; list who else issues in the same microseconds, on every engine, before an early start is priced. A wait in a chain is only lost time if the engine has nothing else in that stretch and is the bound: read what PE does beside the copy (unit 14), and what VectorE does beside PE's wait (unit 8). Work spread "one tile per unit" over stretches where another engine is the bound is free only as long as that engine's neighbour has spare; count it nearly whole where both are near full. And follow an edit on all cores before a verdict: the slowest core of one execution said 0.9 us for e1 where the eight said 4.0, and 7.3 for e6 where they said 5.3.

## What the runs showed of the hardware

- An indirect gather of GpSimd and two loads of 459 KB from ScalarE, issued within half a microsecond of it, don't share evenly: the loads went first, and the gather took 9.7 us to landing instead of 4.2 (medians over eight cores 8.9 and 4.4).
- PE at 1.2 GHz (granted clock 0.50) behind a wait starts the next pair of edge matmuls every 0.37 us (69.75, 70.12, 70.50), against 0.19 at 2.4 GHz (131.70, 131.89, 132.08); the mean granted clock of the cores was 0.980 to 0.997 in the kernel before and 0.944 to 0.967 in the changed one, and e10 has 0.958 to 0.972 without being slower than before: the lower mean alone does not make the kernel slower.
- GpSimd adds 1,344 elements a partition in 3.26 us while a mask of 112 takes 0.42: 12 times the elements for 7.8 times the time. VectorE takes 1.56 us for the same strip (53.60).
